# Attention maxima: the first group of a period reduced bank by bank, with a semaphore per bank

### What is the reference?

```python
qkv = data @ W_qkv + b_qkv                       # data is layernorm(x), (2, 1024, 128)
q, k, v = ...                                    # (n, 1024, 16, 64) each
scores = jnp.einsum('qhd,khd->hqk', q, k)        # for each n
attention = jax.nn.softmax(scores / jnp.sqrt(64.), axis=3)
out = jnp.einsum('nhql,nlhd->nqhd', attention, v).reshape(n, l, DIM) @ W_out + b_out
```

### What does the change do?

The first group of a period (even `i`) is reduced by two instructions, one for each head's bank: the first signals the new semaphore `mx_head`, the second `mx_free`. For the second group, the matmul of head 0 waits for `mx_head`, and a wait for `mx_free` stands between it and the matmul of head 1. The second group is still reduced in one instruction, and the first group still waits for the whole tile.

```diff
-            def max_pair(out, half, qt, kc):
+            def max_pair(out, half, qt, kc, free=None):
...
                 for h in range(2):
...
+                    if h == 1 and free is not None:
+                        pe.wait_ge(s["mx_free"], free)
                     last = nc.tensor.matmul(out[:, h, :], q_hi[st % 2][HALF[h], tok], of, start=True, stop=True)
...
-                wait(pe, s["mx_free"], in_mx[name])
-                max_pair(mx, half, i // 2, i % 2).then_inc(s["mx_full"], 1)
+                if i % 2 == 0:
+                    wait(pe, s["mx_free"], in_mx[name])
+                    max_pair(mx, half, i // 2, 0).then_inc(s["mx_full"], 1)
+                else:
+                    pe.wait_ge(s["mx_head"], (half - 1) * TILES + i // 2 + 1)
+                    max_pair(mx, half, i // 2, 1, free=in_mx[name]).then_inc(s["mx_full"], 1)
...
                 dve.wait_ge(s["mx_full"], in_mx[name] + 1)
-                nc.vector.tensor_reduce(maxima[:, i // 2, :, i % 2], mx[:, :, :], X, ALU.max
-                                        ).then_inc(s["mx_free"], 1)
+                if i % 2 == 0:
+                    nc.vector.tensor_reduce(maxima[:, i // 2, 0:1, 0], mx[:, 0:1, :], X, ALU.max
+                                            ).then_inc(s["mx_head"], 1)
+                    nc.vector.tensor_reduce(maxima[:, i // 2, 1:2, 0], mx[:, 1:2, :], X, ALU.max
+                                            ).then_inc(s["mx_free"], 1)
+                else:
+                    nc.vector.tensor_reduce(maxima[:, i // 2, :, 1], mx[:, :, :], X, ALU.max
+                                            ).then_inc(s["mx_free"], 1)
```

More of the change, by code:

```diff
@@ L2083 @@
 inv_stored inv_sum_ready inverted k_lead ka_ready key_block_added keys_added last_inverted last_keys last_scaled misc_free misc_full
-mx_free mx_full neg_max_ready normalised pair_loaded q_lead raw_ready scores_ready sum_cols_ready v_copied v_made
+mx_free mx_full mx_head neg_max_ready normalised pair_loaded q_lead raw_ready scores_ready sum_cols_ready v_copied v_made
 w_hi_ready w_out_loaded w_split weighed wv_hi_ready wv_split y_added expert_out gate_rows gates_hi gates_lo hidden_sum outs select gated attended
```

### Where does the old version spend its time?

How to read it: one execution, slowest core, us unless ns; L and a number is a source line. 1 busy time by engine, 2 the same in 40 slices (tenths; PEclk the granted TensorE clock), 3 DMA queues, 4 the chain that set the end, 5 groups by cost and what they waited for, 6 DMA issues and landing times.

```text
span 476.7 us, 7778 instructions; the slowest of 8 cores (474.1 to 476.7 us)
## 1 busy us (share of the span) xinstructions
PE 448.1 (94%) x2931; PEld 233.8 (49%) x2931; DVE 282.1 (59%) x559; ACT 243.2 (51%) x362; POOL 319.2 (67%) x189
## 2 busy tenths in 40 slices
PE   3989999999999999999999999999997999978995
PEld 2444444444454454445445454554554453534895
DVE  6776455655655575566657566555479436693433
ACT  4754445555554546545454545545535665412654
POOL 4468698979779797978987997899964935000000
PEclk9999999999999999999999999999999979999999
DMA  4100010201021010106101000110004900000000
GB/s 129 25 13 0 2 34 2 62 2 33 2 44 35 2 29 4 36 1 85 29 7 33 5 23 3 35 23 2 24 1 100 256 0 1 1 0 2 0 1 11
DMA packets 30936, 13.08 MB, mean 27 GB/s; under 512 B 17450, under 2 KB 27828, under 8 KB 30900
## 3 DMA queue, kind: packets, MB, share of 16 engines
q1 hardware_dynamic: 30900, 12.60, 11.4%
HBM read 12.34 MB, written 0.19 MB: 26 GB/s over the span
## 4 chain that ended last, share of the span: by engine, by line
PE 81%; DVE 12%; ACT 3%; issue 1%; DMA 1%; POOL 1%; SPq 0%; DVEq 0%; POOLq 0%
PE pv L454 24%; PE scores L433 15%; PE mx L387 9%; PE misc L363 5%; DVE maxima L819 3%; PE misc L491 3%; DVE stats_half L1096 2%; PE misc L370 2%; PE misc L464 2%; PE scores L439 2%; PE A_half L1652 2%; PE B_half L1652 1%; PE B_half L1524 1%; DMA b_qk<-in_L_attn_b_qkv_dram 1%; DVE y L875 1%
## 5 line engine op out<-in xcount | busy, mean ns | idle before, releaser
L1086 POOL TENSOR_TENSOR key_sum<-key_sum,probs 128x1024 f32<-128x1024 f32 (+1 forms) x96 | 221.4, 2307 | 40.1 <-ACT probs L680 32.6
L819 DVE TENSOR_REDUCE maxima<-mx 128x2 f32<-128x1024 f32 x120 | 146.8, 1223 | 108.9 <-PE mx L387 108.8
L680 ACT ACTIVATE probs<-scores 128x1024 f32<-128x1024 f32 x128 | 124.3, 1023 | 61.6 <-PE scores L433 49.4
L454 PE MATMUL pv<-probs,v 128*64 128x512 f32 x512 | 122.9, 600 | 0.0
L454 PEld LDWEIGHTS pv<-probs,v 128*64 128x64 f32 x512 | 33.3, 136 | 57.9 <-issue 48.7
L1086 POOL TENSOR_TENSOR key_sum<-probs 128x1024 f32<-128x1024 f32 (+1 forms) x16 | 37.4, 2338 | 8.8 <-ACT probs L680 8.8
L433 PE MATMUL scores<-q_odd,keys 64*128 64x512 f32 x256 | 41.9, 405 | 0.0
L387 PE MATMUL mx<-keys,q_odd 64*128 64x512 f32 x128 | 32.6, 507 | 0.3
L433 PE MATMUL scores<-q_hi,keys 64*128 64x512 f32 x128 | 26.7, 413 | 0.0
L433 PEld LDWEIGHTS scores<-q_odd,keys 64*128 64x128 f32 x256 | 24.0, 186 | 4.6 <-ACT probs L680 0.8
L698 ACT CAST shift<-misc 128x512 bf16<-128x512 f32 x16 | 9.4, 587 | 32.8 <-PE misc L406 32.8
(11 more groups left out here) (350 smaller groups left out, 681.6 us busy)
## 6 DMA issues: line engine op xcount, KB each, us to landing
inv_sum<-inv_sums SPq DMA_DIRECT2D x28, 128.0 KB, 3.0
w_raw<-in_L_ffn_W_dram SPq DMA_DIRECT2D x8, 256.0 KB, 6.4
w<-in_L_ffn_W_dram SPq DMA_DIRECT2D x8, 256.0 KB, 7.1
sum_cols<-row_sum SPq DMA_DIRECT2D x56, 1.0 KB, 1.7
x<-in_L_attn_data_dram SPq DMA_DIRECT2D x4, 128.0 KB, 2.7
w_raw<-in_L_attn_W_qkv_dram SPq DMA_DIRECT2D x4, 128.0 KB, 3.5
wv<-in_L_attn_W_qkv_dram SPq DMA_DIRECT2D x2, 256.0 KB, 5.3
w_raw_odd<-in_L_attn_W_qkv_dram SPq DMA_DIRECT2D x4, 128.0 KB, 2.8
```

Of the source, the lines that this page charges most:

```text
L454: last = nc.tensor.matmul(pv[HALF[h], :], v[:, kt, cols], probs[:, u % RING, h, :], start=kt == 0, stop=kt == KEY_TILES - 1)
L680: nc.scalar.activation(probs[:, u % RING, :, :], scores[u % 2][:, :, :], ACT.Exp, scale=HD ** -0.5).then_inc(s["exp_done"], 1)
L819: nc.vector.tensor_reduce(maxima[:, i // 2, :, i % 2], mx[:, :, :], X, ALU.max).then_inc(s["mx_free"], 1)
L1086: nc.gpsimd.tensor_tensor(key_sum[half % 2][:, heads, :], old, probs[:, u % RING, heads, :], ALU.add).then_inc(s["keys_added"], 1)
```

### How long did it take before?

| | |
|---|---|
| time, median of 3 runs | 478.2 us |
| span of the profiled execution, slowest core | 476.7 us |
| TensorE matmuls busy | 448.1 us, 94% |
| TensorE weight loads busy | 233.8 us, 49% |
| VectorE busy | 282.1 us, 59% |
| ScalarE busy | 243.2 us, 51% |
| GpSimd busy | 319.2 us, 67% |
| chain that ended last | TensorE 81%, VectorE 12% |
| of it the matmuls of `mx` | 9% |
| of it the reductions of `mx` | 3% |

### What happened to the run time?

Run time went up by 0.59%.

The changed kernel takes 480.96 us (median of four runs, 480.89 to 481.29) against 478.20 us beside it (477.76 to 478.57): a loss of 2.8 us, a ratio of 1.0059 with a 95% interval of 1.0040 to 1.0079. The page of its profiled execution (480.89 us, span 478.9 us, slowest core) has these lines: the busy times, the chain that ended last, and the groups that answer to the earlier trace rows and to the reductions.

A forecast was written before the change was run, and what follows sets the result against it. TensorE was taken to bound the attention, standing still for VectorE's reduction in some 45 of 60 periods. 45 x 0.06 = 2.7 us later, perhaps half a microsecond returned, gave 480.5 us, range 477.0 to 482.6 us.

The forecast's parts named there:

- What the split costs per period: First group's maxima on VectorE: two reductions end at 1.28 to 1.29 us, about 0.06 us later than one.
- In how many periods it binds: TensorE's second-group loads waiting for the first group's reduction: binding in some 45 of the 60 periods that have maxima.
- That the early matmul gives next to nothing back: Second group's head 0 matmul on TensorE: lone head 1 takes as long as the pair, so going early saves next to nothing.
- The rest: Time returned in attention where head 0 did lead: perhaps half a microsecond in all.
- The other side: Second group's two loads run in turn, 0.09 us each: 0.03 us gained per binding period, about 476.8 us; faster by over 0.2%: 0.22.
- The sum: Whole attention: 45 x 0.06 = 2.7 us later, perhaps half a microsecond of it returned, giving 480.5 us.
- the gross cost: Later end of the second reduction over the binding periods, before anything is returned: 45 x 0.06 = 2.7 us.

The follow-up runs named there:

- the kernel with 448 columns: Whole change, but the first group's second reduction reads 448 of 512 columns, against the kernel before on the second chip (489.23 us): 488.84 us.

### Why was the prediction right?

It forecast 480.5 us and a slower kernel; the changed kernel took 480.96 us against 478.20 us beside it. The main cause is that the first group's maxima, in two VectorE instructions, are ready 0.06 us later than in one (1.288 against 1.225 us after the first starts), and that in 45 of the 60 periods TensorE stands still until they are. On a second chip, where the kernel before took 489.23 us, the split of the reduction alone, with TensorE's code unchanged, took 491.93 us, and its attention grew by 3.2 us. With the second of the two reductions shortened by 64 columns, so that it ended when the single one had ended, the changed kernel took 488.81 and 488.87 us, no more than before the change.

**What the split costs per period.** The prediction put two reductions at 1.28 to 1.29 us against 1.23, from an operation of 512 columns that lasts 0.68 us and lets its follower start after 0.60. The trace after shows 248.00 + 0.68 - 247.39 = 1.29 us. A follower starts 0.60 us after an instruction of 512 columns and 1.14 us after one of 1024 (251.62 - 250.48), which means that each instruction brings some 0.06 us of its own that doesn't overlap with its neighbour. The Trainium skill, "VectorE: DVE Perf Modes", section "The perf-mode tier table (the rule you actually need)", says that `tensor_reduce` has one mode only, an element per cycle; by that rule, at the page's 0.96 GHz, 512 more columns are 533 ns as an estimate, and the trace agrees with its 1225 - 690 = 535 ns.

**In how many periods it binds.** "Some 45 of 60" was right: it is 45, 44 of them after the first 40 us. The way to it was loose, and that the number came out so exactly was in part luck. The 25.4 us of idle time that the prediction took as this wait's held another one, 12 waits of a first group for a reduction that ran late, 9.7 us in the range from 40 to 420 us. They come back unchanged after, and the idle time in question was 26.9 - 9.7 = 17.2 us, 0.39 us each. Only the number of periods went into the sum, so this did no harm.

**That the early matmul gives next to nothing back.** The prediction read the pair's loads as lying on top of each other (a mean of 185 ns, 94 ns of busy time each), so that a lone head 1 takes as long as both. The conclusion holds: the next work's load starts 0.43 us after the pair's load and 0.43 us after head 1's alone. The reason given for it is too short, though, as the loads fill only 0.19 of these 0.43 us. Behind the first group's pair, where the next load has the same shape, it comes after 0.11 us:

```profile
203.65 0.19 PEld L387 LDWEIGHTS mx<-keys,q_hi 64*128 64x128 f32 x2 [0.81 <-issue]
...
203.76 0.19 PEld L433 LDWEIGHTS scores<-q_hi,keys 64*128 64x128 f32 x2
```

So something other than the length of the loads sets the 0.43 us before a load of another shape; the runs show that it is the same for one head as for two, and not what it is. The rest was put at half a microsecond, and it is 0.1 to 0.5 us over the attention. The stretch of reductions is 325.9 us with the split alone and 325.4 us with head 0's lead besides; with the shortened reduction it is 322.4 against 322.7 us, 0.1 us of which is the earlier end of that reduction. The Trainium skill, "TensorEngine Tiling (Array Packing)", section "Key Properties", says that tiles work independently and that "Different tiles can execute LdWeights and Matmul in parallel"; the trace agrees, with two loads of 0.18 us each within 0.19 us.

**The other side.** Loads one after the other, 0.09 us each, would have made a gain of 0.03 us a period. The case needed the next load to follow head 1's 0.09 us sooner than the pair's. Both distances are 0.43 us.

**The sum.** A loss of 45 x 0.06 - 0.5 = 2.2 us was forecast, and 2.7 us were lost in the attention. The term that was sized low is the gross cost: 2.7 us forecast, 3.2 us measured with the split alone. The later end accounts for 45 x 0.063 = 2.8 us of it; what the remaining 0.4 us are is not shown.

**What was not the cause.** One more wait between the two heads' matmuls, with the reduction left whole, changed the attention by -0.1 us and the time by -0.4 us, inside the spread of the kernel before (487.83 to 489.46 us).

### What carries over to other kernels?

When a consumer in an in-order queue waits for a producer, look at the end of the last part: releasing the first part earlier is worth only what the consumer really finishes sooner, and splitting the producer makes the last part end later. Two matmuls in different halves of the array's rows run as one, so one of them ahead of time saves almost nothing, here 0.01 us a period; the split cost 0.06 us. What does pay is fewer columns for the producer: with the second reduction 256 columns shorter the attention lost 12.0 us for 0.27 us off the end, some 4.5 us for each 0.1 us, and the wait still bound. That kernel leaves 256 keys out of a head's maximum; it measures what the columns cost and isn't a version to use.

### What did the runs show of the hardware that was not expected?

An explicit wait that is already met, between two matmuls that run side by side in different rows, is free: their loads stayed within one 0.19 us, and the distance to the next load stayed 0.43 us.

The busy time of weight loads rose from 233.8 to 241.8 us though their number, 2931, and mean length, 185 ns for those of `mx`, stayed the same. Busy time is a union, in which loads that lie on top of each other count once, so it falls or rises with the overlap and says nothing of cost.

The second chip granted a lower clock behind the attention. The windows of one core of the kernel with 448 columns (busy us of TensorE, loads, VectorE, ScalarE and GpSimd with the counts, granted clock, DMA share, GB/s), and of the kernel before on the first chip:

```profile
330.00:400.00 70.00, 66.13 (x410) 35.70 (x406) 39.87 (x128) 37.22 (x61) 47.71 (x50) 0.91 0.25 65
400.00:440.00 40.00, 37.41 (x149) 18.23 (x150) 25.28 (x105) 13.68 (x25) 2.68 (x3) 0.81 0.00 1
```

```profile
400.00:440.00 40.00, 33.79 (x162) 17.02 (x163) 26.20 (x112) 13.31 (x25) 1.86 (x2) 1.00 0.00 1
```

In the first of these kernels the granted clock was 1.00 up to 370 us, 0.93 in the next 10 us and 0.60 in the 10 after them. TensorE had been busy for 97 to 100% of the time from 13 to 360 us, and for 73% from 360 to 370 us. On the first chip it was busy alike, and the same core's clock fell there too, to 0.89 from 370 to 400 us, but came back to 1.00. Why the two chips differ is not shown. The kernel before took 489.2 us on the second instead of 478.2, while its attention, at full clock, can be compared across chips: the kernel with nothing but one more wait had a stretch of 322.6 us there, against 322.7 us for the kernel before on the first.
